# A two-layer graph attention kernel: fewer pairs mixed in f32, three conversions per chunk moved to ScalarE, h scaled ahead of its split, and a reordered prelude and layer-two shift

## The chip, the cores and the metric

The kernel runs on one core of one Trainium2 chip. The metric is device time in microseconds (us) of one execution, lower is better. Engines are named as in the profile: PE is TensorE (matmuls), PEld its weight loads, ACT is ScalarE, DVE is VectorE, POOL is GpSimd, SP is SyncE, which here only issues DMAs.

## What is computed

`x` is 4096 x 128 in f32, `adj` is 4096 x 4096 in int32 (0 or 1). Two layers, each on a layer norm with ReLU, each added to `x`:

```python
h = relu(layernorm(x))
e = leaky_relu((h * W[0]) @ h.T + b[0], 0.2)      # layer one; kind 0 is the only one that occurs in adj
x = x + softmax(where(adj == 1, e, -9e15)) @ h
h = relu(layernorm(x)) @ W1                        # layer two
e = leaky_relu((h @ a1)[:, None] + (h @ a2)[None, :], 0.2)
x = x + elu(softmax(where(adj > 0, e, -9e15)) @ h)
```

The matrix products must hold to about f32 accuracy, so operands are used either in f32 or split into a high and a low f16 part.

## The kernel before

**Tiling.** The 4096 target nodes are cut into C = 8 chunks of 512 columns, the source nodes into 32 tiles of 128 rows. Two tiles make a pair, 16 pairs a chunk, 128 pairs `p` in layer one; in chunk c, pair p has the index k = p mod 16. All engine programs are written out by hand in one order per engine, with semaphores between them.

**Layer one, one pair.** `logits(p)` on TensorE puts e for 256 sources x 512 targets into one of two PSUM buffers `zp[p % 2]`: per tile three f16 products of 512 columns (high x high, high x low, low x high of `hT` and `gT`) and four mask products of 128 columns. `exps(p)` on ScalarE makes two exponentials of 1024 elements (the two slopes of the leaky ReLU). `larger(p)` on VectorE takes their maximum. Then a pair is either *whole* (f32 operands, 8 f32 products of 129 columns, tested by `is_whole`) or *split*: `high(p)` casts the maximum to f16, `lower(p)` takes the rest as f16, and `mix(p)` needs 24 f16 products. `lower(p - 1)` stands in VectorE's program between `larger(p)` and `high(p)`. All pairs of chunk 0 are whole; in later chunks every fourth (k = 3, 7, 11, 15). TensorE's program is `logits(p)`, then `mix(p - 3)`. TensorE waits in `mix(p)` for `lower(p)` (or `larger(p)` of a whole pair), in `logits(p)` for `exps(p - 2)`.

**Conversion.** `convert(p)` turns a half block of `adj` into a bf16 mask. It is called four pairs ahead (AHEAD). In chunk 0 VectorE and GpSimd do it in turn; later ScalarE does the even pairs and VectorE the odd ones. SP stores the masks and loads further `adj` blocks when both halves of a block are converted.

**The scaled copy of h.** `hT` holds h transposed, `gT` the 512 columns of the chunk times the normalised weights, each as high and low f16. For the next chunk `join_h` (VectorE, k = 7) adds the two parts, `make_g` (ScalarE, k = 8) scales and rounds, `low_g` (VectorE, k = 12) takes the rest.

**Closing a chunk.** In the next chunk VectorE runs `close` in five steps (k = 3 to 6: division, residual, statistics; k = 9: normalisation to `u`). Between them GpSimd computes 1/sqrt of the variance (`make_rstd`, L441 and L443); step 4 at k = 9 waits for it. TensorE turns `u` (`turn_u`) and projects it (`project`, k = 13 by mix index); ScalarE keeps the result (`keep_hW`), VectorE fills layer two's tables (`fill`, `table_low`; k = 10, 11, 14, 15, from chunk 2 on).

**The shift of layer two.** Once, in chunk 2's first pair, TensorE runs `spread_t` (L577, 512 columns in f32), then waits for `set_top` on VectorE (L1126 to L1128) ahead of `project(0)` (L572).

**Prelude.** VectorE: statistics of groups 0 and 1, `norm(0)`, `prepare_w0`, `norm(1)`, `convert(0)`, statistics of group 2, `low_turned(0)`, `low_g(0)`, `set_shift`, `norm(2)`, and so on. ScalarE: a table load for the root, `make_h(0)`, the root of |w|, a table load for the exponential, `keep_turned(0)`, `make_g(0)`, `square`. GpSimd: `make_rstd(0)`, constants, `make_rstd(1)`, `make_rstd(2)`, `convert(1)`, `make_rstd(3)`, `convert(3)`.

Layer two starts after the last pair and is bounded by its own products; the change doesn't touch its loop.

Of the kernel before, what the change touches and what calls it, by code (L numbers as in the profile page):

```python
# [14 lines left out]
P = 128  # L15
# [7 lines left out]
LEAST = 2.0 ** -10  # L23
TOP0 = 15 * math.log(2.0)
# [17 lines left out]
WHOLE = 4  # L42
ROUND = 2
EARLY_SUMS, KEEP_BASE0 = 13, 14
JOIN_G, HIGH_G, LOW_G = 7, 8, 12
# [8 lines left out]
def two_layer_graph_attention(nc, x, adj, w0, b0, w1, a1, out):  # L54
# [15 lines left out]
    with ExitStack() as ctx:  # L70
# [18 lines left out]
        gT_hi = [sb(f"gT_hi{r}", [P, CW], F16) for r in range(2)]  # L89
        gT_lo = [sb(f"gT_lo{r}", [P, CW], F16) for r in range(2)]  # L90
# [21 lines left out]
        w0root = sb("w0root", [P, 2], F32)  # L112
# [74 lines left out]
        w0_landed, w1_landed = sem("w0_landed"), sem("w1_landed")  # L187
# [8 lines left out]
        hT_joined, g_high, g_low = sem("hT_joined"), sem("g_high"), sem("g_low")  # L196
# [89 lines left out]

        def wait_converted(eng, p):
            if p < K:
                eng.wait_ge(converted_pool if p % 2 else converted_dve, p // 2 + 1)
            elif p % 2:  # L290
                eng.wait_ge(converted_dve, p // 2 + 1)
            else:
                eng.wait_ge(converted_act, (p - K) // 2 + 1)
# [29 lines left out]
        def _(sp):  # L323
# [97 lines left out]
        def _(pool):  # L421
            nc.gpsimd.memset(minus_half[:, :], -0.5).then_inc(consts_set, 1)
            nc.gpsimd.memset(ones[:, :], 1.0).then_inc(consts_set, 1)
# [3 lines left out]
            pool.wait_ge(consts_set, 5)  # L427
# [22 lines left out]
            make_rstd(0)  # L450
            nc.gpsimd.memset(hcat[:, :, D:TC], 1.0).then_inc(rest_set, 1)
# [30 lines left out]
        def _(pe):  # L482
            def turn_h(g):
                pe.wait_ge(h_made, g + 1)
                if g >= 2:
                    pe.wait_ge(hT_low, g - 1)
                if g == 2:
                    pe.wait_ge(g_low, 1)
# [16 lines left out]
            def logits(p):  # L505
# [69 lines left out]
            def spread_t():  # L575
                pe.wait_ge(uT_kept, 1)
                nc.tensor.matmul(accs[0][:, 0:CW], w1x[:, 1:2].to_broadcast([P, P]), uT[:, :], start=True, stop=True).then_inc(t_spread, 1)  # L577
                pe.wait_ge(top_made, 1)
# [176 lines left out]
        def _(act):  # L755
# [5 lines left out]
            def make_h(g):  # L761
                act.wait_ge(normed, g + 1)
                for t in range(g * CB, (g + 1) * CB):
                    ins = nc.scalar.activation(h_tile(t)[:, 0:D], xs[:, cols(t)], ACT.Relu,
                                               bias=nmr[:, t:t + 1], scale=rstd[:, t:t + 1])
                ins.then_inc(h_made, 1)

            def keep_turned(g):
                act.wait_ge(h_turned, g + 1)
                nc.scalar.activation(hT_hi[:, cols(g, CW)], turned_to(g), ACT.Copy, accum_out=h_part[:, g:g + 1]).then_inc(hT_high, 1)  # L770

            def square():
                act.wait_ge(hT_high, 1)
                nc.scalar.activation(squares, hT_hi[:, 0:CW], ACT.Square, scale=w0root[:, 1:2]).then_inc(squared, 1)
# [28 lines left out]
            def keep_hW(c):  # L803
# [5 lines left out]
                                     ACT.Copy).then_inc(hW_kept, 1)  # L809
                nc.scalar.activation(hWx[:, CB - 1, 0:D + 2], projected_to(c, CB - 1), ACT.Copy).then_inc(hW_kept, 1)  # L810
# [20 lines left out]
            nc.scalar.dma_start(w0all[:, :, :], w0.rearrange("(a k) d -> a k d", a=1).to_broadcast([P, KINDS, D])).then_inc(w0_landed, 16)  # L831
            nc.scalar.dma_start(w0T[:, :], w0.rearrange("k d -> d k"), allow_slow_non_contiguous=True).then_inc(w0_landed, 16)
            nc.scalar.dma_start(bias0[:, :], b0.rearrange("(a k) -> a k", a=1).to_broadcast([P, KINDS])).then_inc(w0_landed, 16)
            act.wait_ge(consts_set, 5)
            load_table(ACT.Sqrt)
            make_h(0)
            act.wait_ge(w_ready, 1)
            nc.scalar.activation(w0root[:, 1:2], w0root[:, 0:1], ACT.Sqrt).then_inc(root_ready, 1)
# [7 lines left out]
            for p in range(PAIRS):  # L846
# [8 lines left out]
                if p % 2 == 0 and K <= p + AHEAD < PAIRS:  # L855
                    convert(p + AHEAD)
# [14 lines left out]
                if k == HIGH_G and c + 1 < C:  # L871
                    make_g(c + 1)
# [94 lines left out]
        def _(dve):  # L967
# [16 lines left out]
            def low_turned(g):  # L984
                dve.wait_ge(hT_high, g + 1)
                if g == 0:
                    dve.wait_ge(g_high, 1)
                nc.vector.tensor_tensor(hT_lo[:, cols(g, CW)], turned_to(g), hT_hi[:, cols(g, CW)], ALU.subtract).then_inc(hT_low, 1)

            def join_h(c):  # L990
                dve.wait_ge(hT_low, c + 1)
                nc.vector.tensor_tensor(h_chunk[:, :], hT_hi[:, cols(c, CW)], hT_lo[:, cols(c, CW)], ALU.add).then_inc(hT_joined, 1)

            def low_g(c):
                dve.wait_ge(g_high, c + 1)
                nc.vector.scalar_tensor_tensor(gT_lo[c % 2][:, :], h_chunk[:, :] if c else turned_to(0), w0n[:, 0:1], gT_hi[c % 2][:, :],  # L996
                                               ALU.mult, ALU.subtract).then_inc(g_low, 1)
# [472 lines left out]
```

## Time and profile before

| | |
|---|---|
| median of 3 runs | 716.16 us (714.66 to 716.19) |
| profiled execution, its time | 716.23 us |
| profiled execution, span of the trace | 714.4 us |
| PE busy | 676.0 us, 95% of the span |
| DVE busy | 626.5 us, 88% |
| ACT busy | 571.9 us, 80% |
| POOL busy | 71.4 us, 10% |

The span is what the trace covers; 1.8 us of the execution's own time lie around it. Busy shares are averages over two layers with different limits, so a change in layer one is read from layer one's stretch (about 20 to 467 us). A row of the timeline gives start, duration, engine, line, operation, operands, and in brackets the engine's idle time before it with what ended it. Instructions of one engine overlap in their tails: what one costs in a row of them is the distance of the starts, not the duration.

### The profile page before, as it was taken

The page shows a single profiled execution, that of the slowest core. Times are in us where ns is not written, and L with a number is a line of the kernel's source. Part 1 is how long each engine was busy: PE and PEld are TensorE (multiplying, and loading weights), DVE is VectorE, ACT ScalarE, POOL GpSimd, SP SyncE. Part 2 cuts the span into 40 slices and gives each one's busy share as a digit, 9 for nine tenths or more (in the row PEclk, how much of TensorE's full clock was granted, in tenths as well). Part 3 has the DMA queues.
Part 4 walks back from the last instruction along what each step waited for, and adds up shares of the span by engine and source line. Part 5 has one row for each costly group of instructions (what it writes and reads, how often), then busy time and mean ns, then how long its engine had stood idle before and what let it go on. Part 6 is the DMA issues. An engine that isn't in the chain of part 4 may idle for free.

```text
span 714.4 us, 17210 instructions
## 1 busy us (share of the span) xinstructions
PE 676.0 (95%) x6995; PEld 552.9 (77%) x6995; DVE 626.5 (88%) x1046; ACT 571.9 (80%) x746; POOL 71.4 (10%) x70
## 2 busy tenths in 40 slices
PE   2999999899999999999999999998899999999995
PEld 1688777677777777777777777788788888888884
DVE  5698799689999999999999999986989889898883
ACT  4997788588888889889889888856979679697661
POOL 4351012003001003003003002010000000000000
PEclk9999999999999999999999999999999999999998
DMA  8867576756676787776776778735786686876800
GB/s 253 278 232 265 198 245 211 233 178 218 230 261 211 234 255 244 239 243 219 247 232 219 246 232 234 169 67 114 168 196 153 158 184 147 194 179 146 192 17 17
DMA packets 210083, 142.17 MB, mean 199 GB/s; under 512 B 135312, under 2 KB 176592, under 8 KB 210000
## 3 DMA queue, kind: packets, MB, share of 16 engines
q1 hardware_dynamic: 208544, 138.66, 67.0%
q0 software_dynamic: 640, 2.10, 0.8%
q8 instruction: 57, 0.93, 0.5%
q10 hardware_dynamic: 816, 0.27, 0.2%
q14 instruction: 26, 0.21, 0.1%
HBM read 71.77 MB, written 35.68 MB: 150 GB/s over the span
## 4 chain that ended last, share of the span: by engine, by line
PE 64%; DVE 13%; issue 12%; ACT 9%; DMA 1%; POOL 0%; POOLq 0%; DVEq 0%; ACTq 0%
PE accs L670 11%; PE zp L672 11%; PE accs L548 8%; PE zp L523 5%; PE zp L519 5%; PE zp L521 5%; PE zp L520 5%; ACT gentle L785 5%; PE accs L551 3%; PE accs L552 3%; PE accs L554 3%; DVE split L1088 2%; DVE prob L1077 2%; DVE whole L1077 2%; PE zp L659 2%
## 5 line engine op out<-in xcount | busy, mean ns | idle before, releaser
L784 ACT ACTIVATE steep<-zp,shift,scale 128x1024 f32<-128x1024 f32 x128 | 154.3, 1205 | 64.4 <-PE zp L523 64.4
L672 PE MATMUL zp<-tables,split 128*128 128x258 f16 x784 | 173.0, 272 | 0.0
L670 PE MATMUL accs<-tables,mask 128*128 128x258 f16 x784 | 173.0, 273 | 0.0
L883 ACT ACTIVATE steep<-s_b,st 128x512 bf16<-128x512 f32 x256 | 161.2, 715 | 3.1 <-DVE split L1226 2.8
L785 ACT ACTIVATE gentle<-zp,shift,slope 128x1024 f32<-128x1024 f32 x128 | 153.5, 1199 | 0.0
L523 PEld LDWEIGHTS zp<-far,mask 128*128 128x128 bf16 x1024 | 79.4, 99 | 61.7 <-issue 2.2
L551 PE MATMUL accs<-hcat,split 128*128 128x129 f16 x672 | 119.5, 219 | 3.5 <-DVE split L1088 3.5
L1077 DVE TENSOR_TENSOR prob<-steep,gentle 128x1024 f32<-128x1024 f32 x84 | 102.7, 1223 | 19.4 <-ACT gentle L785 18.2
L552 PE MATMUL accs<-hcat,split 128*128 128x128 f16 x672 | 119.7, 221 | 0.0
L554 PE MATMUL accs<-hcat,split 128*128 128x129 f16 x672 | 119.3, 218 | 0.0
L1225 DVE TENSOR_TENSOR mask<-steep,adj_in 128x1024 bf16<-128x1024 bf16 x128 | 88.2, 689 | 25.8 <-PE zp L672 13.8
L1088 DVE TENSOR_TENSOR split<-prob,split 128x1024 f16<-128x1024 f32 x84 | 102.5, 1221 | 0.0
L523 PE MATMUL zp<-far,mask 128*128 128x128 bf16 x1024 | 99.7, 220 | 0.0
L519 PE MATMUL zp<-gT_hi,hT 128*128 128x512 f16 x256 | 98.1, 383 | 0.4 <-DVE gT_lo L996 0.3
L521 PE MATMUL zp<-gT_hi,hT 128*128 128x512 f16 x256 | 98.0, 383 | 0.0
L520 PE MATMUL zp<-gT_lo,hT 128*128 128x512 f16 x256 | 98.0, 383 | 0.0
L1226 DVE TENSOR_TENSOR split<-steep,adj_in 128x1024 bf16<-128x1024 bf16 x128 | 87.9, 687 | 0.0
L670 PEld LDWEIGHTS accs<-tables,mask 128*128 128x128 bf16 x784 | 75.8, 97 | 10.7
L672 PEld LDWEIGHTS zp<-tables,split 128*128 128x128 bf16 x784 | 76.2, 97 | 10.0
L441 POOL TENSOR_SCALAR vare<-mv 128x4 f32<-128x4 f32 x16 | 30.3, 1892 | 407.2 <-DVE mv L1110 379.2
L551 PEld LDWEIGHTS accs<-hcat,split 128*128 128x128 f16 x672 | 64.4, 96 | 4.7 <-DVE split L1088 4.7
L554 PEld LDWEIGHTS accs<-hcat,split 128*128 128x128 f16 x672 | 66.2, 99 | 0.0
(171 smaller groups left out, 1067.3 us busy)
## 6 DMA issues: line engine op xcount, KB each, us to landing
adj_in<-in_adj_dram SPq DMA_DIRECT2D x64, 1024.0 KB, 6.4
mask_kept<-mask SPq DMA_DIRECT2D x64, 512.0 KB, 3.3
xs<-in_x_dram SPq DMA_DIRECT2D x8, 256.0 KB, 8.0
s_b<-st_kept SPq DMA_DIRECT2D x8, 256.0 KB, 3.9
out_dram<-u POOLq DMA_DIRECT2D x8, 256.0 KB, 4.7
adj_in<-mask_kept SPq DMA_TRANSPOSE x32, 6.4
w0all<-in_L_gnn_W_dram ACTq DMA_DIRECT2D x1, 256.0 KB, 4.6
a1b<-in_L_gnn_a_dram SPq DMA_DIRECT2D x1, 128.0 KB, 4.6
```

The costliest lines, as they stand in the source:

```text
L519: nc.tensor.matmul(dst, hT_hi[:, cols(t)], g_hi, start=True, stop=False, skip_group_check=True)
L520: nc.tensor.matmul(dst, hT_hi[:, cols(t)], g_lo, start=False, stop=False, skip_group_check=True)
L521: nc.tensor.matmul(dst, hT_lo[:, cols(t)], g_hi, start=False, stop=False, skip_group_check=True)
L523: mm = nc.tensor.matmul(dst[:, cols(j)], mask[:, (p // 2) % MASK_RING, j, cols(t % CB)], far[:, :], start=False, stop=(j == CB - 1), skip_ ...
L551: nc.tensor.matmul(dst, split[:, 0, r, blk], hcat[:, t, 0:TC], start=first, stop=False, skip_group_check=True)
L552: nc.tensor.matmul(dst[:, 0:D], split[:, 0, r, blk], hcat[:, t, TC:TC + D], start=False, stop=False, skip_group_check=True)
L554: mm = nc.tensor.matmul(dst, split[:, 1, r, blk], hcat[:, t, 0:TC], start=False, stop=False, skip_group_check=True)
L670: nc.tensor.matmul(U[j][:, 0:HT], over[:, r, blk], tables[:, 0, t, :], start=False, stop=(t == T - 1), skip_group_check=True)
L672: mm = nc.tensor.matmul(V[j][:, 0:HT], under[:, under_slot(c * K + k), blk], tables[:, 1, t, :], start=False, stop=(t == T - 1), skip_grou ...
L784: nc.scalar.activation(steep[:, r, :], zp[r][:, :], ACT.Exp, bias=shift[:, 8:9], scale=scale0[:, 0:1])
L785: nc.scalar.activation(gentle[:, r, :], zp[r][:, :], ACT.Exp, bias=shift[:, 9:10], scale=slope0[:, :]).then_inc(exped, 1)
L883: ins = nc.scalar.activation(relu[:, n % RELU_RING, i * CW:(i + 1) * CW], s_b[:, c % 2, :], ACT.Relu, bias=st[:, t, 1:2])
```

## The change

Every eighth pair instead of every fourth is whole after chunk 0 (k = 7 and 15). In each later chunk ScalarE takes the conversions of the odd pairs k = 3, 7 and 13 from VectorE. h is scaled by the root of |w| before it is split, so that `gT` is `hT` times the sign: one VectorE operation `flip_g` replaces `join_h`, `make_g` and `low_g`. The root comes from GpSimd's power function instead of a ScalarE table. The prelude is reordered: only kind 0 of the weights is prepared ahead of `norm(0)`, the others arrive by two further DMAs on SP ahead of `load_adj(2)` and are prepared at k = 9 of chunk 0; TensorE runs 14 transposes into an unused PSUM buffer first; tiles of h are turned one by one. `project(0)` goes ahead of `spread_t`, which takes 382 columns; ScalarE's `keep_hW(0)`, not TensorE, waits for the maximum.

```diff
-WHOLE = 4
+WHOLE = 8
+ACT_ODD = (3, 7, 13)
-JOIN_G, HIGH_G, LOW_G = 7, 8, 12
+WARM_UP = 14
+FLIP_G = 12
...
+        def converter(p):
+            if p < K:
+                return "pool" if p % 2 else "dve"
+            return "act" if p % 2 == 0 or p % K in ACT_ODD else "dve"
...
 (SP)        for g in range(4, GROUPS):
                 load_x(g)
+            sp.dma_start(w0all[:, 1:KINDS, :], ...).then_inc(w0_others_landed, 16)
+            sp.dma_start(w0T[:, 1:KINDS], ..., allow_slow_non_contiguous=True).then_inc(w0_others_landed, 16)
             sp.dma_start(w1x[:, 2:D + 2], w1).then_inc(w1_landed, 16)
...
 (GpSimd)    make_rstd(0)
+            pool.wait_ge(w_ready, 2)
+            nc.gpsimd.tensor_tensor(root[:, :], w0abs[:, :], half[:, :], ALU.pow).then_inc(root_ready, 1)
+            pool.wait_ge(root_ready, 1)
...
 (TensorE)   def turn_h(g):
-                pe.wait_ge(h_made, g + 1)
                 for b in range(CB):
+                    pe.wait_ge(h_made, g * CB + b + 1)
...
             def spread_t():
-                pe.wait_ge(uT_kept, 1)
-                nc.tensor.matmul(accs[0][:, 0:CW], w1x[:, 1:2].to_broadcast([P, P]), uT[:, :], ...)
-                pe.wait_ge(top_made, 1)
+                nc.tensor.matmul(accs[0][:, D + 2:CW], w1x[:, 1:2].to_broadcast([P, P]), uT[:, D + 2:CW], ...)
...
+            def warm_up():
+                for n in range(WARM_UP):
+                    nc.tensor.transpose(accs[0][:, cols(n % CB)], ident[:, :], ident[:, :])
...
                 if k == PROJECT and c >= 1:
+                    project(c - 1)
                     if c == 1:
                         spread_t()
-                    project(c - 1)
...
 (ScalarE)   def keep_turned(g):
-                nc.scalar.activation(hT_hi[...], turned_to(g), ACT.Copy, accum_out=...)
+                nc.scalar.activation(hT_hi[...], turned_to(g), ACT.Copy, scale=root[:, :], accum_out=...)
-            def make_g(c): ...
             def keep_hW(c):
+                if c == 0:
+                    act.wait_ge(top_made, 1)
                 nc.scalar.activation(hWx[:, CB - 1, 0:D + 2], projected_to(c, CB - 1), ACT.Copy)
...
-            load_table(ACT.Sqrt)
+            load_table(ACT.Exp)
             make_h(0)
-            act.wait_ge(w_ready, 1)
-            nc.scalar.activation(w0root[:, 1:2], w0root[:, 0:1], ACT.Sqrt)
             act.wait_ge(root_ready, 1)
-            load_table(ACT.Exp)
             keep_turned(0)
-            make_g(0)
             square()
...
-                if p % 2 == 0 and K <= p + AHEAD < PAIRS:
+                if K <= p + AHEAD < PAIRS and converter(p + AHEAD) == "act":
                     convert(p + AHEAD)
...
 (VectorE)
+            def flip_g(c):
+                nc.vector.tensor_scalar(gT[:, c % 2, :, :], hT[:, :, cols(c, CW)], flip[:, :], None, ALU.mult)
-            def join_h(c): ...
-            def low_g(c): ...
             def split_h(g):        # the tiles of k = 3 and 11 too: two casts and two subtractions more
+                if g % 4 == 1:
+                    parts.append((slice(g * CB + 2, (g + 1) * CB), hs_keep[:, kept:kept + 2, 0:D]))
+            def prepare_other_w0(): ...
             def total_h():
+                link(nc.vector.reciprocal(rroot[:, :], root[:, :]))
                 nc.vector.tensor_reduce(h_total[:, :], h_part[:, :], AX.X, ALU.add)
+                nc.vector.tensor_tensor(h_total[:, :], h_total[:, :], rroot[:, :], ALU.mult)
...
             norm_stats(0)
+            prepare_w0()           # kind 0 alone, with |w| and the sign
+            norm(0)
             norm_stats(1)
-            norm(0)
-            prepare_w0()
             norm(1)
+            low_turned(0)
+            flip_g(0)
             convert(0)
+            set_shift()
             norm_stats(2)
-            low_turned(0)
-            low_g(0)
-            set_shift()
             norm(2)
```

## Rows read from the trace of the kernel before

**Rows 1.** Timeline of TensorE: whole mix, logits, split mix, next logits.

```profile
239.13 2.01 PE L548 MATMUL accs<-hs_keep,whole 128*128 128x129 f32 x16
240.98 0.38 PE L519 MATMUL zp<-gT_hi,hT 128*128 128x512 f16 x1
...
242.72 0.22 PE L551 MATMUL accs<-hcat,split 128*128 128x129 f16 x1
...
244.09 0.38 PE L519 MATMUL zp<-gT_hi,hT 128*128 128x512 f16 x1
```

**Rows 2.** Timeline, chunk 2's first pair: `exps`, `spread_t`, `project`, `logits`, `exps`.

```profile
131.82 1.21 ACT L784 ACTIVATE steep<-zp,shift,scale 128x1024 f32<-128x1024 f32 x1 [0.69 <-PE zp L523]
...
133.00 1.07 PE L577 MATMUL accs<-uT,w1x 128*128 128x512 f32 x2
...
137.14 1.88 PE L572 MATMUL accs<-w1x,uT 128*128 128x130 f32 x8 [3.07 <-DVE shift L1128]
138.81 0.63 PE L519 MATMUL zp<-gT_hi,hT 128*128 128x512 f16 x1
...
141.75 1.21 ACT L784 ACTIVATE steep<-zp,shift,scale 128x1024 f32<-128x1024 f32 x1 [6.68 <-PE zp L523]
```

**Rows 3.** Timeline, chunk 3, step k = 10: `larger`, `lower`, last mask products, the mix.

```profile
230.03 1.22 DVE L1077 TENSOR_TENSOR prob<-steep,gentle 128x1024 f32<-128x1024 f32 x1
231.17 1.22 DVE L1088 TENSOR_TENSOR split<-prob,split 128x1024 f16<-128x1024 f32 x1
...
231.68 0.39 PE L523 MATMUL zp<-far,mask 128*128 128x128 bf16 x4
...
232.44 0.23 PE L551 MATMUL accs<-hcat,split 128*128 128x129 f16 x1 [0.38 <-DVE split L1088]
```

**Rows 4.** Timeline of VectorE in chunk 4: steps k = 4, 5 (in parts), 6, 9, 10.

```profile
262.64 1.22 DVE L1077 TENSOR_TENSOR prob<-steep,gentle 128x1024 f32<-128x1024 f32 x1
...
265.78 1.23 DVE L1077 TENSOR_TENSOR prob<-steep,gentle 128x1024 f32<-128x1024 f32 x1 [0.15 <-ACT gentle L785]
266.92 1.22 DVE L1088 TENSOR_TENSOR split<-prob,split 128x1024 f16<-128x1024 f32 x1
268.06 0.69 DVE L1082 CAST split<-prob 128x1024 f16<-128x1024 f32 x1
268.66 0.69 DVE L1063 TENSOR_SCALAR mask<-adj_in 128x1024 bf16<-128x1024 int32 x1
...
270.04 1.21 DVE L1077 TENSOR_TENSOR prob<-steep,gentle 128x1024 f32<-128x1024 f32 x1
...
279.70 1.23 DVE L1077 TENSOR_TENSOR prob<-steep,gentle 128x1024 f32<-128x1024 f32 x1 [1.12 <-ACT gentle L785]
...
284.21 1.22 DVE L1077 TENSOR_TENSOR prob<-steep,gentle 128x1024 f32<-128x1024 f32 x1
```

**Rows 5.** Groups by line and shape: busy time, mean ns of one, idle before.

```profile
L778 ACT ACTIVATE mask<-adj_in 128x1024 bf16<-128x1024 int32 x56 | 58.9, 1052 | 0.0
...
L1263 DVE TENSOR_SCALAR gentle<-h_chunk 128x512 f32<-128x512 f32 x8 | 3.4, 423 | 0.0
```

**Rows 6.** Timeline of GpSimd: the variance in chunk 4, and the first one.

```profile
8.10 0.23 POOL L441 TENSOR_SCALAR vare<-mv 128x4 f32<-128x4 f32 x1 [6.00 <-DVE mv L976]
...
273.44 4.51 POOL L441 TENSOR_SCALAR vare<-mv 128x4 f32<-128x4 f32 x1 [51.20 <-DVE mv L1110]
```

**Rows 7.** Timeline of the prelude: first turn, statistics of groups 2 and 3, `convert(1)`, `logits(2)`.

```profile
11.56 1.09 PE L490 MATMUL accs<-ident,tables 128*128 128x128 f32 x4 [11.56 <-ACT tables L764]
12.35 0.87 DVE L973 BATCH_NORM_STATS2 stat<-xs 128x6 f32<-128x128 f32 x4
...
15.23 1.05 POOL L448 TENSOR_SCALAR mask<-adj_in 128x1024 bf16<-128x1024 int32 x1
...
17.23 0.87 DVE L973 BATCH_NORM_STATS2 stat<-xs 128x6 f32<-128x128 f32 x4
...
24.51 0.38 PE L519 MATMUL zp<-gT_hi,hT 128*128 128x512 f16 x1
```

More of the change, by code:

```diff
@@ L23 @@
 LEAST = 2.0 ** -10
+LEAST_W0 = 2.0 ** -16
 TOP0 = 15 * math.log(2.0)
@@ L88, in two_layer_graph_attention @@
         hs_keep = sb("hs_keep", [P, T // 4, HF], F32)
-        gT_hi = [sb(f"gT_hi{r}", [P, CW], F16) for r in range(2)]
-        gT_lo = [sb(f"gT_lo{r}", [P, CW], F16) for r in range(2)]
+        gT = sb("gT", [P, 2, 2, CW], F16)
         h_chunk = sb("h_chunk", [P, CW], F32)
@@ L111, in two_layer_graph_attention @@
         w0n = sb("w0n", [P, KINDS], F32)
-        w0root = sb("w0root", [P, 2], F32)
+        w0abs = sb("w0abs", [P, 1], F32)
+        root = sb("root", [P, 1], F32)
+        half = sb("half", [P, 1], F32)
+        rw0abs = sb("rw0abs", [P, 1], F32)
+        flip = sb("flip", [P, 1], F32)
+        rroot = sb("rroot", [P, 1], F32)
         scale0 = sb("scale0", [P, KINDS], F32)
@@ L285, in split_before, with converted_by @@
             return 0 if p <= K else (p - K) - (p // WHOLE - K // WHOLE)
-        def wait_converted(eng, p):
[L288 to L293, printed above, removed]
+        def converter(p):
+            if p < K:
+                return "pool" if p % 2 else "dve"
+            return "act" if p % 2 == 0 or p % K in ACT_ODD else "dve"
+        def converted_by(name, p):
+            return sum(converter(n) == name for n in range(p + 1))
+        def wait_converted(eng, p):
+            by = converter(p)
+            done = {"pool": converted_pool, "dve": converted_dve, "act": converted_act}[by]
+            eng.wait_ge(done, converted_by(by, p))
         def wait_block(eng, b):
@@ L575, in spread_t @@
             def spread_t():
[L576 to L578 removed]
+                nc.tensor.matmul(accs[0][:, D + 2:CW], w1x[:, 1:2].to_broadcast([P, P]), uT[:, D + 2:CW], start=True, stop=True,
+                                 skip_group_check=True).then_inc(t_spread, 1)
             def turn_st(c):
@@ L985, in low_turned @@
                 dve.wait_ge(hT_high, g + 1)
[L986 to L990, printed above, removed]
+                nc.vector.scalar_tensor_tensor(hT_lo[:, cols(g, CW)], turned_to(g), root[:, :], hT_hi[:, cols(g, CW)],
+                                               ALU.mult, ALU.subtract).then_inc(hT_low, 1)
+            def flip_g(c):
@@ L991, in join_h @@
                 dve.wait_ge(hT_low, c + 1)
[L992 to L997, printed above, removed]
+                nc.vector.tensor_scalar(gT[:, c % 2, :, :], hT[:, :, cols(c, CW)], flip[:, :], None, ALU.mult).then_inc(flipped, 1)
@@ L1007, in prepare_w0 @@
+                if g % 4 == 1:
+                    kept = (g // 2) * 2
+                    parts.append((slice(g * CB + 2, (g + 1) * CB), hs_keep[:, kept:kept + 2, 0:D]))
+                for tiles, of in parts:
+                    link(nc.vector.tensor_copy(hcat[:, tiles, 0:D], of))
+                    ins = nc.vector.tensor_tensor(hcat[:, tiles, TC:TC + D], of, hcat[:, tiles, 0:D], ALU.subtract)
+                ins.then_inc(h_split, 1)
             def prepare_w0():
                 dve.wait_ge(w0_landed, 48)
-                link(nc.vector.tensor_reduce(scale0[:, :], w0all[:, :, :], AX.X, ALU.max, apply_absolute_value=True))
@@ L1180, in _ @@
                         prepare_w1()
+                    if k == 9:
+                        prepare_other_w0()
                     if k == 12:
@@ L1202, in _ @@
                         table_low(c - 2, k - TABLE_LOW[0])
-                if k == JOIN_G and c + 1 < C:
-                    join_h(c + 1)
-                if k == LOW_G and c + 1 < C:
-                    low_g(c + 1)
+                if k == FLIP_G and c + 1 < C:
+                    flip_g(c + 1)
             def sides(c, q):
```

75 lines of the change are left out of this document (41 added, 34 removed).

## The prediction

> **What bounds the kernel now.** The page's table of busy time comes first: TensorE leads and VectorE is not far behind, so layer one is read as a race of the two. The timeline of TensorE gives the price of its steps [rows 1]: logits 1.74 us (240.98 to 242.72), a split mix 1.37, a whole mix 1.85. An ordinary pair is so 3.11, one with a whole mix 3.59. VectorE reaches the same step k = 10 at 230.03 and 284.21 [rows 3, 4]: a chunk takes 54.18, and chunks 2 to 6 repeat this pattern. The list of waits shows one wait of TensorE in each such chunk, seen in [rows 3]: the last mask products of the logits began at 231.68 and take 0.22 (logits are eight such parts, 1.74 [rows 1]), so the mix could have begun at 231.9; it began at 232.44, behind `lower`, which ended at 232.39. That is 0.54; the other 53.64 are TensorE's own steps. Last comes the one odd place, found in the intervals of ScalarE's first exponential: 9.93 between 131.82 and 141.75 [rows 2]. There TensorE waits 3.07 for the maximum of the shift, and then its clock is at the 1.2 GHz level: 512 columns take 0.63 against 0.38 in [rows 1], `project` 1.88.
>
> **How close VectorE is.** Between the end of `logits(q)` and the mix that needs `lower(q - 1)` TensorE has two mixes and two logits, 6.22. In that time stand two exponentials, 2.3 with their overlap (1.21 each [rows 2]), `larger` 1.14, `lower` 1.22 [rows 4] and three semaphore steps, about 0.25 together: 4.9. VectorE may therefore begin a step 1.3 late; each further late microsecond stops TensorE. A whole mix or other TensorE work in the gap raises the 1.3 by its length. This rule is an estimate from these rows; at k = 10 of chunk 3 it gives a wait of 0.3 where 0.54 is seen.
>
> **The place in chunk 2.** With `project(0)` first and no wait, this step is 1.74 + 1.37, `project` at full clock 0.94 (half of 1.88), `spread_t` 0.7 to 0.8 (1.07 x 382/512 [rows 2]): 4.75. Gain 9.93 - 4.75 = **5.2**. What hides the maximum now: ScalarE needs it only after the next pair's exponentials; VectorE's part of it falls in a step with neither `lower` nor a conversion, so about 1.2 shorter than others. TensorE next needs `keep_hW(0)` three pairs on. If that cover is gone, `keep_hW(0)` blocks ScalarE, and the next exponentials behind it. Ends: 3.1 (only the wait goes) to 5.9 (`spread_t` hidden too). I take 5.2.
>
> **More split pairs, fewer conversions on VectorE.** A chunk has two whole mixes less: TensorE gains 2 x 0.48 = 0.95. VectorE gets 2 x (1.14 + 0.60) = 3.5 more (`lower`, `high` [rows 4]), loses three conversions at 0.60 = 1.8, and `join_h` and `low_g` (two operations of 512) against one `flip_g`. So VectorE's sum rises while TensorE's falls; where it is late decides. ScalarE gets three conversions (1.05 [rows 5]) and loses `make_g`; an odd pair leaves it 3.11 - 2.2 = 0.9, just what one takes, so they stay covered.
> - k = 4, 5: before, step 4 took 2.99 (262.64 to 265.78 less 0.15 idle) and step 5 4.26 [rows 4]. Pair 3 is now split, so step 4 gets a `lower` less the 0.12 that `high` waited: 4.0. Lateness: 4.0 - 3.11 = 0.9 at step 5, 0.9 + 4.26 - 3.11 = 2.05 at step 6. Over 1.3 by **0.75**, in each of chunks 1 to 7.
> - k = 9 to 14: before, step 9 took 4.51 [rows 4]; its conversion goes: 3.91. Lateness 0.8 at step 10, to which I add 0.25 for ScalarE's conversion and `keep_rows` at k = 8. Step 10 (3.48) against a whole mix (3.59): 0.95. Step 11 now has `lower`, `high`, a conversion and a table: 1.14 x 2 + 0.60 x 3 = 4.08: 1.9 at step 12, where `turn_u` (0.44, four transposes, 1.09 with their tail at the slow clock [rows 7]) raises the bound to 1.74. Step 12 is 2.87 + `flip_g` 0.36 against 3.11 + 0.44: 1.6; step 13 (3.48): 1.95 at step 14. Over by **0.65**.
> - The old wait of 0.54 goes: at 279.70 VectorE had stood 1.12 waiting for ScalarE [rows 4], which was late by `make_g` at k = 8.
>
> Chunks 2 to 6: -0.95 - 0.54 + 0.75 + 0.65 = -0.09 each, **-0.45**. Chunk 1 has no tables, so no second wait: -0.95 - 0.54 + 0.75 = **-0.75**. Chunk 7 had no `make_g` and gets no `flip_g`: -0.95 + 0.75 + 0.2 = **0**. `flip_g`, 1024 f16 values, is not in this trace: 0.42 is the row of 512 f32 values (as many bytes) [rows 5], 0.69 that of 1024 values from int32 [rows 4]; from f32 to 16 bits, products of two tensors halved their time, so I take 0.42 (0.36 start to start). At 0.69, five chunks get 0.25 more: +1.25. Other bounds: no late step at all (-0.95 - 0.54 = -1.5 a chunk, -0.95 for chunk 7, in all -9.9) and 0.5 more lateness in both places (+1 a chunk).
>
> **GpSimd.** `make_rstd` of a few values took 0.23 alone, 4.51 beside a busy VectorE [rows 6]; it got through when VectorE stood. VectorE will stand less, and step k = 9 waits for the result. Bounds 0 and 1.28 (both of its operations done only once VectorE stops: 0.23, and for the power the 1.05 of its conversion [rows 7], the nearest row). I take 0.15 in six chunks: **+0.9**. The Trainium skill (GPSIMD Engine Reference, section 1, Specifications) says that GpSimd shares its SBUF interfaces with VectorE and contends with instructions in a two-port mode or with two SBUF inputs. By that rule the whole 1.28 could be paid in each chunk, and the sum would come out near 718; the trace agrees with the contention (4.51 against 0.23), but no row shows VectorE waiting for it. That is the third rival.
>
> **The prelude.** On ScalarE the root, a table load, and `make_g(0)` go from the way to the first exponentials; ahead of `norm(0)` comes `prepare_w0`, and `flip_g(0)` and `convert(0)` stand between `low_turned(0)` and `logits(0)`: these cancel to a few tenths. But the statistics of group 2 now follow `set_shift`. Before, 2.88 lay between them and the start of `convert(1)` (12.35 to 15.23), and `set_shift` ended by 17.2 [rows 7]: `convert(1)` now ends near 17.2 + 2.9 + 1.05 = 21.1, about 1 us after `logits(1)` began before. Group 3's statistics follow, `norm(3)`, `larger(0)`, `low_turned(1)`, and with them `logits(2)` near 25.0 (24.51 before [rows 7]). ScalarE is the bound here for some pairs, so part of this is covered: **+0.3**, ends -0.5 and +1.5. In the upper end stand SP's two further DMAs ahead of `load_adj(2)`, whose block is first needed at `convert(4)`. The 14 transposes take 14 x 0.27 = 3.8 (1.09 for four [rows 7]) from about 2.2 to 6; the first turn can't come before 10. After an idle time of only 3.07 the clock was down [rows 2], so I give them nothing. Extra work in chunk 0 (`split_h`, `prepare_other_w0`, `total_h`, together some 3.3) lies on VectorE where whole mixes bound the pair at 3.59, and costs nothing; uncovered it would be 1 to 2.
>
> **The sum**, against the profiled execution's own 716.23: -5.2 - 0.45 - 0.75 + 0 + 0.9 + 0.3 = -5.2, so **711.0**. The median, 716.16, is the same within its spread.
>
> **The rivals.**
> 1. VectorE isn't late: the lateness rule overstates, all chunks run at TensorE's pace. -5.2 - 9.9 + 0.3 = -14.8: 701.4; half way, 706. For it: VectorE catches up at step 5 and 9 of each chunk in [rows 4]. Against: the rule, if anything, understated the wait of [rows 3]. Chance 0.14.
> 2. The shift's wait only moves, to ScalarE at `keep_hW(0)`: of the 5.2, 3.1 is lost again: 714.1. Chance 0.06.
> 3. The other side: `close` at k = 9 waits for GpSimd in every chunk. It decides from 0.15 + 5.2/6 = 1.0 a chunk on; at the full 1.28, 6 x 1.13 = 6.8 more: 717.8. Chance 0.08.
> 4. The prelude costs 1 to 1.5, by DMA or GpSimd: 712.2. Chance 0.12. That the warm-up holds the clock is on the other side of it: `logits(0)` 1.7 shorter, of which the chain over `convert(1)` leaves at most 0.5: 710.2. Chance 0.05.
>
> Forecast 0.55, its own range 708.5 to 713.5. The range over all reaches down half way into rival 1 and up past rival 2, leaving out rival 3: 706 to 714.3. A measurement of this kernel can tell 0.2%, 1.4 us, from no change: faster means under 714.7. Faster 0.87 (all but rival 3 and the tails), same 0.07, slower 0.06.
>
> **What would show it.** In the profile after: the interval of 9.93 is near 4.7 and no slow matmul stands there; chunks are 54.1 apart; TensorE waits for `lower` twice a chunk, near k = 8 and 16 of its own order; GpSimd's result arrives close to `close` at k = 9. Wrong would be: chunks near 52.7 (rival 1), VectorE idle at `u` behind GpSimd (rival 3), `logits(2)` past 25.5 or the first exponentials past 20.

## The result and the profile after

The changed kernel takes **709.62 us** (709.53 to 709.64, 4 runs), the kernel before 716.12 (714.66 to 716.19, 4 runs): ratio 0.9914, 95% interval 0.9897 to 0.9931, so 6.5 us faster. The forecast was 711.0, its own range 708.5 to 713.5. The profiled execution's span fell from 714.4 to 707.8. The page's table of busy time (each engine's sum, its share of the span, instructions):

```profile
PE 672.0 (95%) x7121; PEld 547.8 (77%) x7121; DVE 633.5 (90%) x1059; ACT 582.8 (82%) x756; POOL 53.8 (8%) x72
```

TensorE's sum fell by 4.0, VectorE's rose by 7.0, yet the time fell by 6.5: sums don't tell where. The timeline of TensorE does, by the first product of `logits` at pairs 0, 16, 32, 48, 64, 112 and 127:

```profile
15.15 0.61 PE L536 MATMUL zp<-gT,hT 128*128 128x512 f16 x1 [0.64 <-DVE mask L1088]
...
76.39 0.38 PE L536 MATMUL zp<-gT,hT 128*128 128x512 f16 x1
...
129.64 0.38 PE L536 MATMUL zp<-gT,hT 128*128 128x512 f16 x1
...
183.72 0.38 PE L536 MATMUL zp<-gT,hT 128*128 128x512 f16 x1
...
237.53 0.38 PE L536 MATMUL zp<-gT,hT 128*128 128x512 f16 x1
...
398.91 0.38 PE L536 MATMUL zp<-gT,hT 128*128 128x512 f16 x1
...
449.51 0.38 PE L536 MATMUL zp<-gT,hT 128*128 128x512 f16 x1
```

The same products in the kernel before, at pairs 16, 32, 48, 112 and 127:

```profile
75.72 0.38 PE L519 MATMUL zp<-gT_hi,hT 128*128 128x512 f16 x1
...
129.88 0.38 PE L519 MATMUL zp<-gT_hi,hT 128*128 128x512 f16 x1
...
189.92 0.38 PE L519 MATMUL zp<-gT_hi,hT 128*128 128x512 f16 x1
...
406.64 0.38 PE L519 MATMUL zp<-gT_hi,hT 128*128 128x512 f16 x1
...
457.15 0.38 PE L519 MATMUL zp<-gT_hi,hT 128*128 128x512 f16 x1
```

The differences by stage:

| stage | before | after | change | predicted |
|---|---|---|---|---|
| start to pair 16 (prelude, chunk 0) | 75.72 | 76.39 | +0.67 | +0.3 |
| chunk 1 | 54.16 | 53.25 | -0.91 | -0.75 |
| chunk 2 | 60.04 | 54.08 | -5.96 | -5.2 - 0.09 |
| chunks 3 to 6 | 216.72 | 215.19 | -1.53 | 4 x -0.09 |
| chunk 7 to its last pair | 50.51 | 50.60 | +0.09 | 0 |
| last pair to the end of the span | 257.25 | 258.29 | +1.04 | 0 |
| GpSimd, in the chunks | | | 0 | +0.9 |
| sum | 714.4 | 707.8 | -6.6 | -5.2 |

**Chunk 2's first pair**, the timeline that answers to [rows 2]:

```profile
132.18 1.22 ACT L804 ACTIVATE steep<-zp,shift,scale 128x1024 f32<-128x1024 f32 x1
132.76 1.11 PE L589 MATMUL accs<-w1x,uT 128*128 128x130 f32 x8
133.71 0.81 PE L593 MATMUL accs<-uT,w1x 128*128 128x382 f32 x2
136.29 1.20 ACT L804 ACTIVATE steep<-zp,shift,scale 128x1024 f32<-128x1024 f32 x1 [0.85 <-PE zp L540]
136.39 0.55 DVE L1151 TENSOR_REDUCE top<-accs 128x1 f32<-128x382 f32 x1
137.17 0.15 DVE L1153 TENSOR_SCALAR shift<-top 128x1 f32<-128x1 f32 x1
138.48 0.49 ACT L822 ACTIVATE hWx<-accs 128x390 f32<-128x390 f32 x1
138.86 0.28 ACT L827 ACTIVATE hWx<-accs 128x130 f32<-128x130 f32 x1
```

The interval of 9.93 is 4.11. ScalarE begins the first of the two exponentials without an idle time, 2.54 behind TensorE's first product of that pair, and the second 1.94 behind it: ScalarE was 0.6 late for the first. TensorE's own step is therefore 4.71, where the prediction summed 4.75. TensorE waits for nothing, and `project` takes 0.95 start to start. VectorE takes the maximum only at 136.39, 1.9 after `spread_t`; nobody waits, as `keep_hW(0)` (L822, L827) comes at 138.48, after the maximum, without an idle time.

**TensorE's two waits in a chunk**, in chunk 4, behind steps 6 and 14 (answering to [rows 3]); the bracket is the engine's idle time:

```profile
267.01 0.23 PE L568 MATMUL accs<-hcat,split 128*128 128x129 f16 x1 [0.49 <-DVE split L1113]
...
293.41 0.23 PE L568 MATMUL accs<-hcat,split 128*128 128x129 f16 x1 [0.18 <-DVE split L1113]
```

Counted from where the mask products in front of them were issued, as the prediction did for [rows 3], they are 0.66 and 0.35. They stand where the lateness rule put them.

**VectorE's steps** 4, 5, 6 and 7 of chunk 4 (the starts of `larger`, answering to [rows 4]), and GpSimd's two operations with the step that needs them:

```profile
256.44 1.23 DVE L1102 TENSOR_TENSOR prob<-steep,gentle 128x1024 f32<-128x1024 f32 x1
...
260.36 1.22 DVE L1102 TENSOR_TENSOR prob<-steep,gentle 128x1024 f32<-128x1024 f32 x1
...
264.61 1.21 DVE L1102 TENSOR_TENSOR prob<-steep,gentle 128x1024 f32<-128x1024 f32 x1
...
267.77 1.19 DVE L1102 TENSOR_TENSOR whole<-steep,gentle 128x1024 f32<-128x1024 f32 x1
...
268.01 1.03 POOL L457 TENSOR_SCALAR vare<-mv 128x4 f32<-128x4 f32 x1 [50.83 <-DVE mv L1135]
269.13 1.86 POOL L459 TENSOR_TENSOR rstd<-vare,minus_half 128x4 f32<-128x4 f32 x1
...
275.67 1.11 DVE L1142 TENSOR_SCALAR u<-xs,mv,rstd 128x128 f32<-128x128 f32 x4
```

Step 4 takes 3.92, step 5 4.25 (predicted 4.0 and 4.26); `larger` of step 6 starts 1.98 after its exponential's end (predicted 2.05). GpSimd is done at 270.99, 4.7 ahead of `u`, and not close to it as the prediction expected.

**The prelude** (answering to [rows 7]): statistics of group 2 on VectorE, `convert(1)` on GpSimd, `logits(1)`, `convert(3)` on GpSimd with `larger(0)` on VectorE beside it, `low_turned(1)`, `logits(2)`:

```profile
16.48 0.86 DVE L984 BATCH_NORM_STATS2 stat<-xs 128x6 f32<-128x128 f32 x4
...
19.34 1.04 POOL L464 TENSOR_SCALAR mask<-adj_in 128x1024 bf16<-128x1024 int32 x1
...
20.49 0.38 PE L536 MATMUL zp<-gT,hT 128*128 128x512 f16 x1 [1.60 <-issue]
...
22.52 1.04 POOL L464 TENSOR_SCALAR mask<-adj_in 128x1024 bf16<-128x1024 int32 x1
22.54 2.09 DVE L1102 TENSOR_TENSOR split<-steep,gentle 128x1024 f32<-128x1024 f32 x1
24.56 0.74 DVE L997 SCALAR_TENSOR_TENSOR hT<-accs,root,hT 128x512 f16<-128x512 f32 x1
...
25.44 0.38 PE L536 MATMUL zp<-gT,hT 128*128 128x512 f16 x1 [2.02 <-DVE hT L997]
```

**The end of layer one**: the last pair's first exponential, TensorE's mixes of pairs 125 and 126, and layer two's first mask product on VectorE:

```profile
451.45 1.21 ACT L804 ACTIVATE steep<-zp,shift,scale 128x1024 f32<-128x1024 f32 x1 [0.24 <-PE zp L540]
...
453.80 0.23 PE L568 MATMUL accs<-hcat,split 128*128 128x129 f16 x1 [1.01 <-DVE split L1113]
...
457.28 0.23 PE L568 MATMUL accs<-hcat,split 128*128 128x129 f16 x1 [0.98 <-DVE split L1113]
...
457.75 0.68 DVE L1250 TENSOR_TENSOR mask<-steep,adj_in 128x1024 bf16<-128x1024 bf16 x1
```

Layer two's first product on VectorE stands 6.30 behind that exponential; before it was 5.22 (459.09 to 464.31). From there on both kernels keep the same distances to 0.04 up to the output.

### The profile page after: what moved, and what is told of

It is laid out like the page before. It is cut to its first block, busy times and chain, and to the rows that moved or that the text cites. A ratio compares the mean times of both kernels' runs of the same rounds, so it can differ in the third digit from the quotient of the medians.

```text
span 707.8 us, 17504 instructions
## 1 busy us (share of the span) xinstructions
PE 672.0 (95%) x7121; PEld 547.8 (77%) x7121; DVE 633.5 (90%) x1059; ACT 582.8 (82%) x756; POOL 53.8 (8%) x72
## 4 chain that ended last, share of the span: by engine, by line
PE 59%; DVE 21%; issue 15%; ACT 3%; DMA 1%; POOL 1%; ACTq 0%; POOLq 0%; DVEq 0%
PE accs L691 11%; PE zp L693 11%; DVE prob L1102 7%; PE accs L565 6%; DVE split L1113 5%; PE zp L540 4%; PE zp L536 4%; PE zp L538 4%; PE zp L537 4%; PE accs L568 3%; PE accs L569 3%; PE accs L571 3%; PE zp L680 2%; PE accs L666 2%; ACT steep L894 1%
## 5 line engine op out<-in xcount | busy, mean ns | idle before, releaser
L568 PE MATMUL accs<-hcat,split 128*128 128x129 f16 x784 | 139.7, 219 | 6.4 <-DVE split L1113 6.4
L569 PE MATMUL accs<-hcat,split 128*128 128x128 f16 x784 | 139.7, 222 | 0.0
L571 PE MATMUL accs<-hcat,split 128*128 128x129 f16 x784 | 139.3, 218 | 0.0
L1102 DVE TENSOR_TENSOR prob<-steep,gentle 128x1024 f32<-128x1024 f32 x98 | 119.5, 1219 | 13.1 <-ACT gentle L805 12.7
L1113 DVE TENSOR_TENSOR split<-prob,split 128x1024 f16<-128x1024 f32 x98 | 119.4, 1218 | 0.0
L536 PE MATMUL zp<-gT,hT 128*128 128x512 f16 x256 | 97.4, 380 | 4.3 <-DVE hT L997 2.0
L537 PE MATMUL zp<-gT,hT 128*128 128x512 f16 x256 | 97.5, 381 | 0.0
L538 PE MATMUL zp<-gT,hT 128*128 128x512 f16 x256 | 97.4, 381 | 0.0
L568 PEld LDWEIGHTS accs<-hcat,split 128*128 128x128 f16 x784 | 75.1, 96 | 9.2 <-DVE split L1113 8.8
L798 ACT ACTIVATE mask<-adj_in 128x1024 bf16<-128x1024 int32 x77 | 81.4, 1058 | 0.0
L571 PEld LDWEIGHTS accs<-hcat,split 128*128 128x128 f16 x784 | 77.4, 99 | 0.0
```

The costliest lines, as they stand in the source:

```text
L537: nc.tensor.matmul(dst, hT_hi[:, cols(t)], g_lo, start=False, stop=False, skip_group_check=True)
L568: nc.tensor.matmul(dst, split[:, 0, r, blk], hcat[:, t, 0:TC], start=first, stop=False, skip_group_check=True)
L569: nc.tensor.matmul(dst[:, 0:D], split[:, 0, r, blk], hcat[:, t, TC:TC + D], start=False, stop=False, skip_group_check=True)
L571: mm = nc.tensor.matmul(dst, split[:, 1, r, blk], hcat[:, t, 0:TC], start=False, stop=False, skip_group_check=True)
L1102: nc.vector.tensor_tensor(to, steep[:, r, :], gentle[:, r, :], ALU.max).then_inc(maxed, 1)
L1113: nc.vector.tensor_tensor(split[:, 1, p % SPLIT_RING, :], prob[:, p % 2, :], split[:, 0, p % SPLIT_RING, :], ALU.subtract).then_inc(p_low, 1)
```

## The experiments

**Theory.** TensorE sets the pace of layer one; VectorE costs only where its lateness exceeds what TensorE has to spare (about 1.3), and the place in chunk 2 carries most of the gain. **Rivals**: VectorE's conversions and splits are covered, so that only TensorE's work counts; or the gain is spread over the chunks.

In all experiments layer two's mask blocks come by plain loads instead of transposing ones, so layer two masks with untransposed blocks and gives another output; layer one is untouched. Executions of one kernel differ here by up to 4 us, and the traces differ in TensorE's clock in the prelude (last section), so the stages of the traces are compared beside the medians:

| kernel | median us | pair 16's first exponential | chunk 2's interval | chunks 3 to 6 apart | layer two's first mask product behind the last first exponential |
|---|---|---|---|---|---|
| before | 716.12 | 77.66 | 9.93 | 54.18 | 5.22 |
| changed | 709.62 | 78.34 | 4.11 | 53.80 | 6.30 |
| plain_loads | 711.28 | 79.94 | 4.11 | 53.79 | 6.29 |
| top_wait_back_2 | 714.87 | 78.31 | 8.77 | 53.80 | 6.29 |
| top_alone_2 (on before) | 710.88 | 77.58 | 4.71 | 54.17 | 5.22 |
| whole4_2 | 709.31 | 78.43 | 4.57 | 53.62 | 5.21 |
| whole4_odd_none | 709.87 | 79.95 | 4.71 | 53.62 | 5.21 |
| odd_none | 717.26 | 79.98 | 4.71 | 54.88 | 6.36 |
| no_warm_2 | 710.93 | 78.24 | 4.11 | 53.80 | 6.30 |
| stats_early | 708.50 | 77.20 | 4.11 | 53.80 | 6.30 |
| early_flip_2 | 706.29 | 77.04 | 4.11 | 53.40 | 6.29 |
| combo4 | 706.89 | 77.00 | 4.57 | 53.62 | 5.21 |
| combo8 | 702.59 | 76.67 | 4.11 | 52.80 | 6.29 |
| combo8_end | 702.14 | 77.08 | 4.11 | 52.80 | 5.22 |

### plain_loads: the base

```diff
-                sp.dma_start_transpose(turned_mask[:, slot, :, :], mask_kept[cols(c, CW), cols(q, PW)])
+                sp.dma_start(turned_mask[:, slot, :, :].rearrange("p (b h) n -> p b (h n)", b=CB),
+                             mask_kept[cols(c, CW), cols(q, PW)].rearrange("(b p) m -> p b m", p=P))
```

> The base of the experiments: the changed kernel, with layer two's mask blocks loaded by plain DMAs of the same bytes instead of transposing ones (layer two then masks with untransposed blocks; layer one is untouched). Layer one must keep its times: last first-exponential at 451.4, chunks 53.80 apart. Layer two is bounded by its products, so 709.6 within 1, with only its start open (the first block's landing).

Chunks and layer two keep their times, but the total, 711.28, lies outside the 709.6 within 1. The 1.6 more are all ahead of pair 16: TensorE's clock fell in `logits(2)`, see the last section.

### top_wait_back_2 and top_alone_2: the place in chunk 2

```diff
 (changed kernel, spread_t)
+                pe.wait_ge(top_made, 1)
```

> Plain loads as in the base, and the order of project(0) and spread_t kept, but TensorE waiting for the maximum behind spread_t again. The maximum was ready at 137.4 in the changed kernel, spread_t's end was at 134.5. Theory (the wait and the clock that falls behind it are what cost): the interval of 4.11 becomes 7 to 9, with matmuls of 512 columns at 0.63 instead of 0.38 after it: 3 to 5 over the base. Rival (the order alone gives the gain, the wait has cover on TensorE): the same as the base.

```profile
137.36 0.61 PE L536 MATMUL zp<-gT,hT 128*128 128x512 f16 x1 [2.88 <-DVE shift L1154]
...
140.93 1.20 ACT L805 ACTIVATE steep<-zp,shift,scale 128x1024 f32<-128x1024 f32 x1 [5.51 <-PE zp L540]
```

The interval is 8.77: 2.88 of waiting, and the whole of the next `logits` at the low clock level (0.61 and 0.63 for 512 columns). So it is the wait on TensorE with the slow products behind it, not the order, that cost: 4.66 over the base.

```diff
 (kernel before)
-                    if c == 1: spread_t()
                     project(c - 1)
+                    if c == 1: spread_t()        # 382 columns, without its two waits
 (keep_hW)
+                if c == 0: act.wait_ge(top_made, 1)
```

> The kernel before (with plain loads of layer two's mask blocks) with one part of the change alone: project(0) ahead of spread_t, which takes 382 columns, and ScalarE's keep_hW(0) instead of TensorE waits for the maximum. Theory (the place in chunk 2 carries the gain): the interval of 9.93 becomes 4.1 to 4.7, all other chunks stay 54.18 apart, so 716.1 - 5.8 = 710.3 (710.0 to 711.0). Rival (the wait only moves to ScalarE): 3.1 of it stays, 713.5 to 714.5. Rival (part of the place's gain needs the other parts, VectorE being late there): an interval of 5 to 6, 711.5.

```profile
131.72 1.21 ACT L783 ACTIVATE steep<-zp,shift,scale 128x1024 f32<-128x1024 f32 x1 [0.69 <-PE zp L523]
...
136.43 1.20 ACT L783 ACTIVATE steep<-zp,shift,scale 128x1024 f32<-128x1024 f32 x1 [1.46 <-PE zp L523]
```

4.71, where the prediction's sum of steps was 4.75; the other chunks keep 54.17. This part alone gives 5.22 of the 6.5.

### whole4_2, odd_none and whole4_odd_none: split pairs and conversions

```diff
 whole4_2           -WHOLE = 8              +WHOLE = 4
 odd_none           -ACT_ODD = (3, 7, 13)   +ACT_ODD = ()
 whole4_odd_none    both
```

> Plain loads as in the base, and every fourth pair whole again, all else kept. Theory (fewer whole pairs is a trade: TensorE gains 0.95 a chunk and waits 0.66 + 0.35 more for VectorE, and 1.08 more at the end of layer one): chunks 3 to 6 come out at 53.64, 0.16 shorter than the 53.80 of the changed kernel, chunk 1 0.3 longer, the end of layer one about 0.8 shorter: 1.3 under the base (0.2 to 1.8). Rival (VectorE is covered, the whole mixes are simply what TensorE pays): 7 x 0.95 = 6.7 over it.

> Plain loads as in the base; all odd conversions on VectorE again, every eighth pair whole as in the change. Theory (VectorE's lateness decides, and each conversion of 0.60 is added to it whole): 0.6 more at k = 6 and at k = 12 to 14 and some 0.5 at the end of the chunk: chunks 3 to 6 at 55.5 (54.8 to 55.8) instead of 53.80, in all 8 to 10 over the base. Rival (VectorE has room, its conversions are covered): chunks stay at 53.80.

> Plain loads as in the base; every fourth pair whole and all odd conversions on VectorE, as before the change; what is left of the change in a chunk is flip_g in place of join_h, make_g and low_g. Theory (the old wait of 0.54 came from make_g on ScalarE, and the moved conversions are needed only because more pairs are split): chunks 3 to 6 at 53.64 (53.6 to 53.8). Rival (the old wait went because VectorE converts less): 54.18 as before.

With every fourth pair whole, chunks are 53.62 apart and TensorE waits for `lower` nowhere in them, whether ScalarE or VectorE does the odd conversions. So the old wait of 0.54 went with `make_g` and the two VectorE operations beside it, which `flip_g` replaced together; as VectorE stood 1.12 waiting for ScalarE there [rows 4], `make_g` is the likely part, but it wasn't removed alone. The three moved conversions pay only for the split pairs. The two edits together cost 0.18 in each of chunks 3 to 6, 0.10 in chunk 7 and 1.09 at the end of layer one, and give 0.4 in chunks 1 and 2. From pair 16's first exponential to the end of the span it takes 629.5 with them, 628.0 without them (whole4_odd_none) and 628.0 with the split pairs alone taken back (whole4_2): that half of the change is a loss of 1.5. With split pairs and no moved conversions VectorE is late at four places and the chunk is 54.88; the size was overstated (55.5 a chunk, 8 to 10 in all, where that stretch is 6.9 longer): the expectation added the lateness of each place in full, though a wait at one place leaves less of it for the next.

### no_warm_2: the 14 transposes

```diff
-WARM_UP = 14
+WARM_UP = 0
```

> Plain loads as in the base, without the 14 transposes at the start of TensorE. Theory (they give nothing, the idle 5.23 behind them undoes them): the first matmuls keep their times, first exponential at 18.54, the base within 0.2. Rival (they make the clock rise at 17.7 instead of 21.2): the end of logits(0) 0.4 later, logits(1) at the slow level 1.7 longer; the part that convert(1) and low_turned(1) do not hide is 0.3 to 1.0 over the base.

`logits(1)` and `logits(2)` without the transposes, and then `logits(2)` and `logits(3)` of the base, which has them:

```profile
20.40 0.59 PE L536 MATMUL zp<-gT,hT 128*128 128x512 f16 x1 [0.89 <-issue]
...
25.35 0.38 PE L536 MATMUL zp<-gT,hT 128*128 128x512 f16 x1 [0.94 <-DVE hT L997]
```

```profile
25.38 0.54 PE L536 MATMUL zp<-gT,hT 128*128 128x512 f16 x1 [1.72 <-DVE hT L997]
...
28.70 0.47 PE L536 MATMUL zp<-gT,hT 128*128 128x512 f16 x1
```

The rival's mechanism is there, against the theory: without the transposes `logits(1)` runs at the low level (0.63 a product), and the first exponential of pair 1 is at 24.01 instead of the changed kernel's 22.94. But pair 16's is at 78.24 against 78.34: `logits(2)` waits for `low_turned(1)` in both. The transposes give nothing at the end of chunk 0.

### stats_early: the prelude's loss

```diff
             norm_stats(1)
+            norm_stats(2)
             norm(1)
             low_turned(0)
             flip_g(0)
             convert(0)
             set_shift()
-            norm_stats(2)
```

> Plain loads as in the base, and the statistics of group 2 ahead of norm(1), where VectorE waited 1.54 for GpSimd, instead of behind set_shift. Theory (the loss of 0.68 up to the first exponential of chunk 1 comes from these statistics: convert(1), low_turned(1) and logits(2) wait for them): logits(1) at 18.8 instead of 20.49, logits(2) at 22.5 to 23.5 instead of 25.44, pair 16's first exponential 1 to 2 earlier (76.3 to 77.3), and no idle time long enough for the clock to fall: 1 to 2 under the base's undisturbed prelude (708.0 to 709.0). Rival (ScalarE's steps of 4.4 bound chunk 0 whatever TensorE does): 78.3 as in the changed kernel, 709.6.

```profile
19.47 0.63 PE L536 MATMUL zp<-gT,hT 128*128 128x512 f16 x1
...
23.69 0.38 PE L536 MATMUL zp<-gT,hT 128*128 128x512 f16 x1
```

`logits(1)` starts at 19.47 and `logits(2)` at 23.69, 1.75 earlier than in the changed kernel, though both later than expected; pair 16 is 1.14 earlier, more than the whole loss. The statistics behind `set_shift` were the cause, and TensorE, not ScalarE, bounds chunk 0 of the changed kernel from pair 5 on (its first exponential waits 0.47 for TensorE, at 36.73).

### early_flip_2, combo8, combo4 and combo8_end: one wait at a time

All have the early statistics.

```diff
 early_flip_2  -FLIP_G = 12    +FLIP_G = 2
 combo8        the same, and   -ACT_ODD = (3, 7, 13)   +ACT_ODD = (3, 7, 9, 13)
 combo4        -WHOLE = 8      +WHOLE = 4
 combo8_end    combo8, and is_whole(p): ... or p == PAIRS - 5
```

> The version with the early statistics, with flip_g at k = 2 instead of k = 12 alone (three odd conversions on ScalarE as in the change). Theory (each wait has its own cause): the wait of 0.35 at the end of each chunk goes, the one of 0.66 behind k = 6 stays: chunks 3 to 6 at 53.45, in all 2 under the version with the early statistics. Rival (VectorE is late all the chunk through, and what is gained at one place is lost at the next): 53.8.

> Plain loads as in the base and the early statistics, every eighth pair whole as in the change; also the conversion of k = 9 on ScalarE (four odd ones), and flip_g at k = 2, where VectorE has 0.56 idle, instead of k = 12. Theory (VectorE's lateness at two places is all that a split pair more costs): lateness at k = 6 falls from 1.98 to 1.38 and at k = 14 from 1.75 to 1.26, both about the 1.3 that TensorE has to spare, so the waits of 0.66 and 0.35 go and chunks 3 to 6 are 52.8 (52.7 to 53.1): 5 to 6 under the version with the early statistics alone, 702.5 to 703.5 where the prelude is undisturbed. Rival (ScalarE, with five conversions in a row at k = 2 to 6, becomes late instead): chunks of 53.3 or more.

> Plain loads as in the base and the early statistics, with every fourth pair whole. Theory (both effects add): chunks 3 to 6 at 53.62, pair 16's first exponential at 77.2, layer two 1.08 earlier behind the last exponential: 709.6 - 1.1 - 1.4 = 707.1 where the prelude is undisturbed. Rival (with the early statistics the fewer split pairs no longer matter): 708.5.

> The version combo8, with one pair more whole: pair 123, the fifth from the end of layer one. Theory (the 1.08 that layer two starts later comes from VectorE, which at the last three pairs is 0.75 to 1.12 late and has nothing behind it to hide that): one lower and one high less let VectorE catch up, the first mask products of layer two stand 5.2 behind the last first-exponential instead of 6.29, TensorE pays 0.41 for the whole mix: 0.6 to 0.7 under combo8. Rival (the start of layer two is bound by ScalarE's ReLUs or the landing of the mask): 6.3 as before, 0.4 over combo8.

Moving `flip_g` takes away the wait of 0.35 (chunks 53.40), the fourth conversion that of 0.66 (52.80). What stays in combo8, `larger` 1.33 late at step 6 and 1.36 at step 14 of chunk 4, delays TensorE by 0.05 and 0.03: the 1.3 of the prediction's rule holds. The group of the mix's first products, by line and shape, in the changed kernel and then in combo8; the last number is the idle time ahead of it:

```profile
L568 PE MATMUL accs<-hcat,split 128*128 128x129 f16 x784 | 139.7, 219 | 6.4 <-DVE split L1113 6.4
```

```profile
L568 PE MATMUL accs<-hcat,split 128*128 128x129 f16 x784 | 139.6, 219 | 2.0 <-DVE split L1113 2.0
```

The 2.0 that is left are the two mixes at the end of layer one. One more whole pair there brings layer two's start from 6.29 to 5.22 behind the last exponential for 0.45 more in chunk 7: a gain of 0.6 in the traces; the medians differ by 0.45, but the runs overlap. combo4's sum came out at 706.89 for 707.1 expected. combo8 and combo8_end beat both kernels, by 7.0 and 7.5 against the changed one (combo8_end's ratio to before is 0.9808, interval 0.9789 to 0.9827); with the transposing loads they were not run, but layer one is the same code there and the base's layer two kept its times.

## Why the prediction was right

- **The place in chunk 2**, -5.2. Chunk 2 exceeds its neighbours by 5.86 before (60.04 - 54.18) and by 0.28 after (54.08 - 53.80): 5.58. Alone the part gave 5.22. The difference of 0.36 is `spread_t`, partly hidden by the wait of 0.35 that the other chunks have at that place: the end "spread_t hidden too" was half true. Rival 2 is false.
- **A chunk**, -0.09, measured -0.38. By differences of chunks: two whole mixes fewer 53.62 - 52.80 = 0.82 (taken 0.95; the two steps themselves are 0.46 shorter each, 0.92, and combo8 pays 0.1 for its remaining lateness); the old wait 54.18 - 53.62 = 0.56 (0.54); the wait behind step 6 53.40 - 52.80 = 0.60 (0.75); the one behind step 14 53.80 - 53.40 = 0.40 (0.65). Every mechanism stands; the last term was mis-sized, by a lateness of 1.75 at step 14 where the prediction had 1.95. `flip_g` took 0.48, 0.40 start to start (taken 0.42 and 0.36). By the Trainium skill (VectorE: DVE Perf Modes, section The perf-mode tier table) a `tensor_scalar` of bf16 between SBUF tensors is in the fastest mode. `flip_g` is f16, as wide, and the trace agrees: 0.48 against 0.69 for the conversion of as many values from int32.
- **Rival 1**, VectorE not late, is false for the change. Its price is about right: in combo8, where the lateness was taken away, a chunk is 52.80, near its 52.7.
- **Chunk 7**, 0: right up to the last pair (+0.09, from -0.92 for the mixes, +0.66 behind step 6 and +0.36 for chunk 6's step 14, which TensorE pays in chunk 7; the prediction's +0.2 had no row behind it). The failed step is what it left out behind that pair. TensorE has no more `logits` there to spend the 1.3 on, so VectorE's lateness of 0.75 to 1.12 at the last three pairs delays layer two by 1.04. combo8_end showed it.
- **GpSimd**, +0.9, measured 0: a wrong step. It priced a wait that had 3.7 of cover in the trace of before: in chunk 4 GpSimd's second operation ended at 279.48, after the slow variance of [rows 6], and `u` came at 283.19:

```profile
219.26 1.04 POOL L441 TENSOR_SCALAR vare<-mv 128x4 f32<-128x4 f32 x1 [48.13 <-DVE mv L1110]
...
277.89 0.69 DVE L1082 CAST split<-prob 128x1024 f16<-128x1024 f32 x1
278.03 1.45 POOL L443 TENSOR_TENSOR rstd<-vare,minus_half 128x4 f32<-128x4 f32 x1
...
283.19 1.11 DVE L1117 TENSOR_SCALAR u<-xs,mv,rstd 128x128 f32<-128x128 f32 x4
```

  The first row shows, too, that one of the seven variances took 1.04; the prediction took 4.51 for all. After the change each takes 1.03 to 1.11, though VectorE is busier, and the result is 4.6 to 4.7 early. The Trainium skill's rule on the shared interfaces (GPSIMD Engine Reference, section 1) agrees with the spread of 0.23 to 4.51. No chunk pays for that spread: rival 3 is false. The prediction's "it got through when VectorE stood" fits the slow ones: all six ended 0.05 behind the start of a cast on VectorE, ahead of which VectorE stood only 0.03 (the cast at 277.89 here). Had the one of chunk 4 after the change waited as long, for the same cast at 271.87, `rstd` would by these rows (an estimate) have been done near 273.5, still 2 ahead of `u`. Why an operation takes the short or the long way stays open. It isn't the change: top_alone_2 runs the code of before up to chunk 2, and its variance in chunk 1 took 1.11 where before had 4.59. All seven took 1.03 to 1.11 there, and chunks 3 to 6 stayed 54.17 apart.
- **The prelude**, +0.3, measured +0.67: the chain was right (`logits(2)` at 25.44 for 25.0), but TensorE's backlog isn't covered by ScalarE, it stays until pair 16. Two misses in the chain offset each other: `convert(1)` ended at 20.38, not 21.1, and `larger(0)` took 2.09 beside GpSimd's conversion, where it took 1.23 before. The transposes give nothing, as taken, but the reason given is half of it. The clock is low at `logits(0)` with and without them (0.61 and 0.63 a product). Yet in all eleven traces with them the products come to 0.38 between 17.4 and 20.8, in the one without only behind 23; the wait for `low_turned(1)` hides that.

The forecast was 1.4 too slow: 0.9 for GpSimd, 1.6 in chunks 1 to 6 and 0.4 at the place too much; 0.4 in the prelude and 1.1 in chunk 7 and behind it too little. That 2.9 too much and 1.5 too little offset each other in part is luck; the place in chunk 2, which carries most of the gain, is not. Each error lies within the bounds of its term, except that of the end, which had none.

## What to carry to other kernels

Where two engines race, write down for each step how late the second may be, and see which steps exceed it: here that rule placed both waits, and moving one operation of 0.48 to a step with idle time and one of 0.60 to another engine gave 5.9 (708.50 to 702.59), nearly as much as the whole change. Look at the end of the race by itself, since slack ends there. And before a single row is multiplied by six, look at the other five, and at how long before its use the result is there.

## What the runs showed of the hardware

TensorE's clock in the prelude makes 1.6 us between two traces of the same code. In the changed kernel's profile `logits(2)` begins after 2.02 idle and runs at 0.38 a product, the 2.4 GHz level; in the base's, which is the same code up to there, it begins after 1.72 idle and falls to 0.63, the 1.2 GHz level (granted clock 0.50 from 26.5 to 28.5), until 28.70, and pair 16 is 1.6 later. So the longer idle time cost nothing and the shorter one 1.6. Of the seven traces with the changed kernel's order of the statistics, three fall in `logits(2)` (plain_loads, odd_none, whole4_odd_none: pair 16's first exponential at 79.94 to 79.98) and four don't (78.24 to 78.43). What decides is open.

GpSimd's time for four values a partition in layer one's chunks falls into two groups, 1.03 to 1.12 and 3.91 to 4.59: the larger in six of seven chunks before, the smaller in all seven after and in all seven of every experiment. Each of the larger ended 0.05 behind the first VectorE instruction that had a pause, of 0.03, ahead of it.
